# Two GNN layers over a 10000 x 10000 adjacency: features of 14 instead of 16 column blocks held through the first pass, nine raw tiles instead of seven

## The chip, the cores and the metric

The kernel runs on one core of one Trainium2 chip. The metric is the device time of one execution in microseconds. "PE" is the matrix engine (TensorE), "PEld" its weight loads, "DVE" VectorE, "ACT" ScalarE, "POOL" GpSimd, "SP" the queue of SyncE, which here issues the loads of the adjacency.

## The reference, cut to what matters

```
h  = relu(layernorm(x))                                   # 10000 x 128
x1 = x + relu(adj @ (items @ Wi.T + bi) + h @ Wu.T + bu)  # first layer
h2 = relu(layernorm(x1))
A  = adj + I;  d = rowsum(A) ** -0.5
out = x1 + d[:, None] * (A @ (d[:, None] * (h2 @ W.T + b)))   # second layer
```

Everything is float32. The adjacency is dense in memory, 400 MB, and both layers need all of it. The second layer's features s = d * (h2 @ W.T + b) of a row block exist only when the first layer of that block is done, which takes a whole row of the adjacency.

## The kernel before

**Tiles.** Rows and columns are cut into 20 blocks of 512 (the last has 272). The row block b is the width of a product (512 columns on PE, 272 in the last block); a column block g is two **units** of two 128-row chunks each. One unit of a full block is a raw tile `adj_sb` of 128 x 1024 float32, 512 KB in one load. The last column block is one full unit and an "edge" unit of 16 rows.

**Products in three parts.** A unit is split: ACT rounds the raw tile to a high part (`round_up`, line 535, into `adj_high`), and VectorE or GpSimd subtracts to get the low part (`take_low`, line 757 on DVE, 425 on POOL, into `adj_low`). Features are split likewise (`h_high`, `h_low` for the first layer, `s_high`, `s_low` for the second). A chunk then takes three products: high by high, high by low (both line 885), low by high (line 892). In the first blocks some units are "native": they go to PE unsplit (line 876). Four high and four low tiles rotate (RING). DVE units of the first pass get their high part a second time in PSUM (`copy_up`, line 542), from which DVE subtracts.

**Two passes.** The first pass goes through all row blocks b = 0 to 19 and for each through all 20 column blocks, 40 units. It builds the first layer (bank z1) and the row sums (DVE, lines 769, 775, 778, into the PSUM bank `acc`). A column block whose second features are already known and held, g < known(b) = min(b, HELD), is also multiplied by them, into bank z2, while it is in SBUF: six products a chunk instead of three. These sums go to DRAM (`part_dram`). The second pass reads, for each b, only the column blocks from known(b) to 19 again and does the second layer with them: 216 column blocks, 432 units. The order of the column blocks within a row block is worked out by `column_blocks`, which spreads blocks of three and of six products evenly, a new one first.

**What HELD sets.** `s_high` and `s_low` have room for HELD = 16 column blocks. Second features of later blocks (16 to 18) are written to DRAM in the first pass and brought back into the space of `h_high`, which is used up at the end of the first pass (`fill_room`, `load_s`; the space is `room`). In the second pass's first block ACT copies each into `h_high` (line 661) and DVE makes its low part (line 846), after the units named in BACK. The rest of that space takes x1 and part sums that the second pass will need (27 transfers of 256 KB at the end of the first pass); what finds no place is loaded during the second pass from POOL's queue.

**What RAW sets.** Raw tiles rotate through RAW = 7 slots. SP issues the loads in order, and the load of a unit waits until the unit RAW places before it is used up:

```
if t.at >= RAW:
    before = PLAN[t.at - RAW]
    if before.phase == 1:
        sp.wait_ge(row_sums, 2 * before.at + 2)
    if before.split:
        sp.wait_ge(highs_made, before.n + 1)
        wait_low(sp, before)
    else:
        sp.wait_ge(natives_used, before.n + 1)
sp.dma_start(raw(t), adj_of(t)).then_inc(raw_in[t.slot], 16)
```

**The block's turn.** When row block b begins, PE may not write z1 before ACT has taken the last block's sum out of it. ACT does that at the fourth unit, k = 3: it first rounds the units k = 0 to 2 of the new block, then copies half of the row sums (`half_of_sums`, line 557, after the last row sum of the old block), then takes z1 (`take_z`, line 566). DVE needs that half for `fold_sums` (line 761) before its first row sum of the new block. At k = 37 DVE runs `second_features` of the block before: the low part of s (line 740) and the x1 update (line 743). In the second pass DVE takes the sum of block b - 1 at k = 4 of block b (`take_sum`, line 820) and finishes it (`finish`, line 831) at k = 11, or, if blocks have under 12 units, at k = 3 of the block after.

Of the kernel before, what the change touches and what calls it, by code (L numbers as in the profile page):

```python
# [22 lines left out]
PACKED = 64 + EDGE  # L23
UNITS = 40
UNIT = 2 * BLOCK
RAW = 7
RING = 4
HELD = 16
AHEAD_OF_LOADS = 6
AHEAD = 3  # L30
DENSE = 7
NATIVES = [8, 7, 6, 5, 4, 3, 2, 1, 1, 1, 0, 0, 0, 0, 0, 0, 0, 0, 0, 0]
NATIVE_ORDER = list(range(18, 10, -1))
BACK = (7, 17, 27)
SCRATCH = 1024
LN_EPS = 1e-5

# [5 lines left out]
def landed(n):  # L43
    return 16 * n
# [16 lines left out]
def known(b):  # L61
    return min(b, HELD)

# [6 lines left out]
class Unit:  # L70
# [32 lines left out]
    @property  # L103
    def slot(self):
        return self.at % RAW

    @property
    def loads(self):
        return self.at // RAW + 1

# [16 lines left out]
def column_blocks(b):  # L127

    last = [b - 1 if 1 <= b <= HELD else 0]
    left = [g for g in range(BLOCKS) if g not in last]  # L130
    fresh = [g for g in left if g >= known(b)]
    first = ([g for g in fresh if g in native_blocks(b)] or fresh)[:1] if b else []
    left = [g for g in left if g not in first]
    share = sum(lead(b, g) for g in left) / len(left)
    out, have = list(first), 0
    for i in range(len(left)):
        best = min(left, key=lambda g: (abs(have + lead(b, g) - share * (i + 1)), g))
        left.remove(best)
        have += lead(b, best)
        out.append(best)  # L140
    return out + last
# [49 lines left out]
SECOND_PASS = [[t for t in PLAN if t.phase == 2 and t.b == b] for b in range(BLOCKS)]  # L191
ROOMS = [2 * g + k for g in column_blocks(LAST) if LAST - HELD < g < LAST for k in range(2)]
S_ROOMS, X1_ROOMS, PART_ROOMS = ROOMS[:LAST - HELD], ROOMS[LAST - HELD::2], ROOMS[LAST - HELD + 1::2]
SUMMED = sum(t.phase == 1 for t in PLAN)
# [3 lines left out]
def gnn_two_layers(nc, x, adj_main, adj_edge, adj_rest, adj_corner, items, w_item_t, b_item, w_user_t, b_user,  # L198
                   w_out_t, b_out, out):
    ctx = ExitStack()  # L200
    with ctx:
        def sb(name, shape, dt=F32):
            return ctx.enter_context(nc.sbuf_tensor(name, shape, dt))
# [4 lines left out]
        def sem(name):  # L208
            return ctx.enter_context(nc.semaphore(name))

        x1_dram = nc.dram_tensor("x1_dram", (BLOCKS, P, CHUNKS * F), F32, kind="Internal").ap()
        part_dram = nc.dram_tensor("part_dram", (BLOCKS, F, BLOCK), F32, kind="Internal").ap()
        s_dram = nc.dram_tensor("s_dram", (BLOCKS - HELD, P, CHUNKS * F), F32, kind="Internal").ap()

# [3 lines left out]
        room = sb("room", [P, 2 * CHUNKS_OF_ALL * F])  # L218
        s_high = sb("s_high", [P, HELD * CHUNKS * F], F32R)
        s_low = sb("s_low", [P, HELD * CHUNKS * F], F32R)  # L220
        adj_high = [sb(f"adj_high{i}", [P, UNIT], F32R) for i in range(RING)]
        adj_low = [sb(f"adj_low{i}", [P, UNIT], F32R) for i in range(RING)]
        adj_sb = [sb(f"adj{i}", [P, UNIT]) for i in range(RAW)]

# [46 lines left out]
        edge_item_made = sem("edge_item_made")  # L271
        raw_in = [sem(f"raw_in{i}") for i in range(RAW)]
        highs_made = sem("highs_made")
# [48 lines left out]
        def raw_items(i):  # L322

            return item_tmp[i % len(item_tmp)]
# [46 lines left out]
        def second_at(e):  # L371

            return (s_high, s_low, e * CHUNKS * F) if e < HELD else (h_high, h_low, (e - HELD) * CHUNKS * F)
# [3 lines left out]
        def _(sp):  # L377
            for t in PLAN:
                if t.at < UNITS:
                    for i in items_ahead(t.at):  # L380
# [6 lines left out]
                        sp.dma_start(raw_items(i)[:, :], items[ITEMS[i]]).then_inc(items_in[i % len(item_tmp)], 16)  # L387
# [3 lines that stand above are left out]
# [84 lines left out]
        def _(act):  # L475
# [100 lines left out]
            def load_s(i):  # L576
                act.wait_ge(S["s_stored"], landed(i + 1))
                act.dma_start(room_of(S_ROOMS[i]), s_dram[i]).then_inc(s_in[i], 16)
# [68 lines left out]
            for b in range(BLOCKS):  # L647
                for k, t in enumerate(SECOND_PASS[b]):
                    if b == 0:
                        fill_room(UNITS + k)  # L650
                        if k == 3:
# [4 lines left out]
                            load_s(LAST - HELD - 1)  # L656
                        if k in BACK:
                            i = BACK.index(k)
                            act.wait_ge(s_in[i], landed(1))
# [15 lines left out]
        def _(dve):  # L675
# [83 lines left out]
            def fold_sums(e):  # L759
                dve.wait_ge(S["acc_half"], done(e))  # L760
                dve.tensor_tensor(fold[:, 0:width(e)], acc[:, 0:width(e)], fold[:, 0:width(e)], ALU.add).then_inc(
                    S["fold_made"], 1)
# [73 lines left out]
            for b in range(BLOCKS):  # L836
                units = SECOND_PASS[b]
                for k, t in enumerate(units):
                    if b == 0:
                        if k == 1:  # L840
                            fold_sums(LAST)
                        if k - 1 in BACK:
                            i = BACK.index(k - 1)
                            at = second_at(HELD + i)[2]
# [252 lines left out]
```

## Time and profile before

| | us |
|---|---|
| median of 3 runs | 2288.42 (2287.3 to 2289.92) |
| the profiled execution's own time | 2284.52 |
| its span, first to last instruction | 2282.7 |
| PE busy | 2234.7 (98%) |
| DVE busy | 2040.7 (89%) |
| ACT busy | 1646.2 (72%) |
| POOL busy | 991.5 (43%) |

The span leaves 1.8 us of the profiled execution outside of it, and this execution is 3.9 us under the median. A matmul's busy time overlaps the next one's, so the pace of PE is read from start to start. The first pass runs from 9 to 1697 us of the span, the second from there to its end.

### The profile page before, as it was taken

What the parts mean: (1) busy time and instruction counts of PE and PEld (TensorE: products, weight loads), DVE (VectorE), ACT (ScalarE), POOL (GpSimd) and SP (SyncE); (2) the same over time, 40 slices, a digit from 0 to 9 for tenths busy, and PEclk for the clock granted to TensorE, in tenths of its full rate; (3) what the DMA queues carried; (4) which work ended last, traced back from release to release, by engine and by line L of the source; (5) the groups of instructions that cost most, each with busy time, mean ns of one, the idle gap of its engine ahead of it and who ended that gap; (6) DMA issues with size and microseconds to landing.
All of it is one profiled execution on the core that took longest, in us unless ns stands there. A gap on an engine that the chain in (4) does not pass through costs nothing.

```text
span 2282.7 us, 32521 instructions
## 1 busy us (share of the span) xinstructions
PE 2234.7 (98%) x10117; PEld 1799.9 (79%) x10117; DVE 2040.7 (89%) x3050; ACT 1646.2 (72%) x1930; POOL 991.5 (43%) x554
## 2 busy tenths in 40 slices
PE   7899999999999999999999999999999999999998
PEld 4566777787788888787888888888897888888887
DVE  7999999899999999879888787878779999899998
ACT  6666666677887877766767676666668777777776
POOL 6665776685556556555454454545430000000000
PEclk9999999999999999999999999999999999999999
DMA  9888888777787777666676666667699999999997
GB/s 383 326 302 312 284 288 305 266 281 270 275 270 267 262 246 259 226 228 224 221 252 212 213 221 201 226 200 232 190 360 365 406 399 392 398 395 397 385 382 282
DMA packets 196653, 662.20 MB, mean 290 GB/s; under 512 B 22576, under 2 KB 23520, under 8 KB 196480
## 3 DMA queue, kind: packets, MB, share of 16 engines
q1 hardware_dynamic: 175808, 620.25, 76.2%
q10 hardware_dynamic: 18144, 31.74, 3.9%
q0 software_dynamic: 2528, 8.14, 0.9%
q8 instruction: 80, 1.31, 0.2%
q14 instruction: 93, 0.76, 0.1%
HBM read 641.94 MB, written 16.01 MB: 288 GB/s over the span
## 4 chain that ended last, share of the span: by engine, by line
PE 76%; DVE 10%; issue 6%; DMA 3%; ACT 2%; POOL 1%; SPq 0%; ACTq 0%; DVEq 0%; POOLq 0%
PE z L885 47%; PE z L892 24%; DVE acc L775 4%; DMA adj<-in_adj_main 3%; DVE adj_low L757 2%; PE z L876 2%; POOL adj_low L425 1%; ACT ps_high L542 1%; PE ps_x L942 1%; ACT adj_high L535 1%; DVE x L720 1%; PE ps_x L907 1%; PE ps_x L929 1%; PE ps_x L927 1%; PE ps_x L928 1%
## 5 line engine op out<-in xcount | busy, mean ns | idle before, releaser
L535 ACT ACTIVATE adj_high<-adj 128x1024 fp32r<-128x1024 f32 (+1 forms) x1116 | 1134.8, 1037 | 321.9 <-PE z L885 98.7
L425 POOL TENSOR_TENSOR adj_low<-adj,adj_high 128x1024 fp32r<-128x1024 f32 (+1 forms) x373 | 876.0, 2355 | 668.5 <-ACT adj_high L535 652.6
L775 DVE TENSOR_TENSOR acc<-acc,adj 128x512 f32<-128x512 f32 (+1 forms) x1492 | 905.3, 674 | 2.2
L885 PE MATMUL z<-adj_high,h_high 128*128 128x512 f32 (+1 forms) x1688 | 668.2, 397 | 18.7 <-POOL h_low L418 9.3
L885 PE MATMUL z<-adj_high,h_low 128*128 128x512 f32 (+1 forms) x1688 | 648.5, 385 | 0.0
L892 PE MATMUL z<-adj_low,h_high 128*128 128x512 f32 (+1 forms) x1688 | 517.1, 388 | 14.3 <-POOL adj_low L425 8.1
L757 DVE TENSOR_TENSOR adj_low<-adj,ps_high 128x1024 fp32r<-128x1024 f32 (+2 forms) x351 | 404.5, 1152 | 138.6 <-ACT ps_high L542 91.3
L757 DVE TENSOR_TENSOR adj_low<-adj,adj_high 128x1024 fp32r<-128x1024 f32 (+1 forms) x412 | 485.7, 1212 | 36.5 <-ACT adj_high L535 26.1
L885 PE MATMUL z<-adj_high,s_high 128*128 128x512 f32 (+1 forms) x1280 | 492.2, 385 | 1.2 <-ACT r_t L566 1.2
L885 PE MATMUL z<-adj_high,s_low 128*128 128x512 f32 (+1 forms) x1280 | 490.6, 384 | 0.0
L542 ACT ACTIVATE ps_high<-adj 128x1024 fp32r<-128x1024 f32 (+2 forms) x351 | 341.1, 972 | 169.8 <-DVE adj_low L757 122.2
L885 PEld LDWEIGHTS z<-adj_high,h_high 128*128 128x128 f32 x1688 | 318.2, 188 | 92.7 <-issue 12.8
L892 PE MATMUL z<-adj_low,s_high 128*128 128x512 f32 (+1 forms) x1280 | 388.2, 384 | 0.3 <-DVE adj_low L757 0.3
L892 PEld LDWEIGHTS z<-adj_low,h_high 128*128 128x128 f32 x1688 | 311.9, 188 | 90.0 <-POOL adj_low L425 18.0
L885 PEld LDWEIGHTS z<-adj_high,h_low 128*128 128x128 f32 x1688 | 318.3, 189 | 65.8 <-issue 6.7
L885 PEld LDWEIGHTS z<-adj_high,s_high 128*128 128x128 f32 x1280 | 240.3, 188 | 49.4 <-ACT r_t L566 1.4
L885 PEld LDWEIGHTS z<-adj_high,s_low 128*128 128x128 f32 x1280 | 240.3, 188 | 47.5
L892 PEld LDWEIGHTS z<-adj_low,s_high 128*128 128x128 f32 x1280 | 238.0, 188 | 49.1 <-DVE adj_low L757 1.6
L466 POOL DMA_DIRECT2D out_dram<-normed x21 | 11.6, 551 | 341.7 <-DVE normed L831 339.8
L462 POOL DMA_DIRECT2D room<-part_dram x6 | 3.2, 538 | 200.5 <-DVE r_t L820 200.5
L876 PE MATMUL z<-adj,s_high 128*128 128x512 f32 x176 | 79.6, 594 | 3.2 <-ACT r_t L566 3.2
L876 PE MATMUL z<-adj,s_low 128*128 128x512 f32 x128 | 61.2, 612 | 2.1 <-ACT r_t L566 2.1
(82 smaller groups left out, 990.3 us busy)
## 6 DMA issues: line engine op xcount, KB each, us to landing
adj<-in_adj_main SPq DMA_DIRECT2D x1146, 512.0 KB, 5.2
adj<-in_adj_rest SPq DMA_DIRECT2D x46, 272.0 KB, 3.7
x_in<-in_x ACTq DMA_DIRECT2D x40, 256.0 KB, 5.2
x_dram<-x ACTq DMA_DIRECT2D x20, 256.0 KB, 2.9
out_dram<-normed POOLq DMA_DIRECT2D x19, 256.0 KB, 5.6
part_dram<-part ACTq DMA_DIRECT2D x18, 256.0 KB, 2.2
room<-x_dram ACTq DMA_DIRECT2D x14, 256.0 KB, 5.8
room<-part_dram ACTq DMA_DIRECT2D x13, 256.0 KB, 5.4
```

The source lines that it names most:

```text
L425: pool.tensor_tensor(low(t), raw(t), high(t).bitcast(F32), ALU.subtract).then_inc(pool_lows, 1)
L535: act.activation(high(t), raw(t), ACT.Copy).then_inc(highs_made, 1)
L542: act.activation(high_in_psum(t).bitcast(F32R), raw(t), ACT.Copy).then_inc(psum_highs, 1)
L720: last = dve.scalar_tensor_tensor(out=x1[0:rows, lo:hi], in0=x1[0:rows, lo:hi], scalar=0.0, in1=x_in[0:rows, lo:hi], op0=ALU.max, op1=ALU.add)
L757: dve.tensor_tensor(low(t), raw(t), known_high, ALU.subtract).then_inc(lows_made, 1)
L775: dve.tensor_tensor(acc[:, at], acc[:, at], raw(t)[:, at], ALU.add).then_inc(row_sums, 1)
L876: last = pe.matmul(z[:, 0:w], chunk(whole_of(t.g), j % CHUNKS)[0:t.rows, :], raw(t)[:, i * w:(i + 1) * w], start=starts and i == 0, stop=e ...
L885: last = pe.matmul(z[:, 0:w], chunk(features[k], first + i)[0:t.rows, :], high(t)[:, i * w:(i + 1) * w], start=starts and i == 0 and k == ...
L892: last = pe.matmul(z[:, 0:w], chunk(features[0], first + i)[0:t.rows, :], low(t)[:, i * w:(i + 1) * w], start=False, stop=ends and i == le ...
L907: last = pe.transpose(ps_t[:, c * P:c * P + rows], chunk(src, c)[0:rows, :], ident[0:rows, 0:rows])
L927: pe.matmul(mix_of(c, rows), fold[:, at], one_bi[:, :], start=True, stop=False)
L928: pe.matmul(mix_of(c, rows)[:, 1:1 + F], r_t[:, at], wi[:, :], start=False, stop=False)
```

## The change

Three numbers change: RAW from 7 to 9, HELD from 16 to 14, BACK from (7, 17, 27) to (5, 10, 15, 20, 25). Two raw tiles take 8 KB a partition, and two column blocks of `s_high` and `s_low` give back 8 KB.

```
-RAW = 7
+RAW = 9
 RING = 4
-HELD = 16
+HELD = 14
...
-BACK = (7, 17, 27)
+BACK = (5, 10, 15, 20, 25)
```

From HELD it follows that known(b) is 14 from row block 14 on. In the first pass one column block loses its products with s in row block 15, and two in each of the blocks 16 to 19: nine in all, 36 chunks with three products each. The second pass has 225 column blocks and 450 units; its blocks 15 to 19 have 12 units each instead of 10, 8, 8, 8, 8. The blocks 0 to 14 of the first pass keep their order. Features 14 to 18, five instead of three, go to DRAM and back. The used-up space takes 21 transfers of x1 and part sums instead of 27, and POOL's queue loads 18 in the second pass instead of 12.

SP's queue at the start of the first pass, with tile numbers: `adj0` to `adj8` are the raw slots, the `in_items` rows are the item features of the first layer that are loaded between them. Here the eighth raw load stands first with a sign.

```order
 L387 DMA x1<-in_items 128x512
 L397 DMA adj6<-in_adj_main 128x1024
-L397 DMA adj0<-in_adj_main 128x1024
+L397 DMA adj7<-in_adj_main 128x1024
 L387 DMA part<-in_items 128x512
-L397 DMA adj1<-in_adj_main 128x1024
-L397 DMA adj2<-in_adj_main 128x1024
+L397 DMA adj8<-in_adj_main 128x1024
+L397 DMA adj0<-in_adj_main 128x1024
```

The loads stand in the same order; the first one that goes to a slot already used is the tenth instead of the eighth, and each later one takes the slot of the unit nine places back.

DVE near the end of row block 15 of the first pass: 757 and 775 are a unit's low part and row sums, 740 and 743 the `second_features` of block 14.

```order
 L778 TENSOR_TENSOR acc<-acc,adj 128x1024
 L757 TENSOR_TENSOR adj_low<-adj,ps_high 128x1024
-L775 TENSOR_TENSOR acc<-acc,adj 128x512 x4
-L757 TENSOR_TENSOR adj_low<-adj,ps_high 128x1024
-L775 TENSOR_TENSOR acc<-acc,adj 128x512 x2
-L740 TENSOR_TENSOR s_low<-normed,s_high 128x512
+L775 TENSOR_TENSOR acc<-acc,adj 128x512 x2
 L743 SCALAR_TENSOR_TENSOR x<-normed,d_sb,x 128x128 x4
 L775 TENSOR_TENSOR acc<-acc,adj 128x512 x2
```

The low part of s (740) is gone there and one block later; the edge unit stands two units later, so the unit ahead of 743 has moved to before it (the rows further up have it with a +).

DVE in the first block of the second pass, after the row sums are folded (761): 846 is the low part of a feature that came back.

```order
 L761 TENSOR_TENSOR fold<-acc,fold 128x272
-L757 TENSOR_TENSOR adj_low<-adj,adj_high 128x1024 x7
+L757 TENSOR_TENSOR adj_low<-adj,adj_high 128x1024 x5
 L846 TENSOR_TENSOR h_low<-room,h_high 128x512
-L757 TENSOR_TENSOR adj_low<-adj,adj_high 128x1024 x4
+L757 TENSOR_TENSOR adj_low<-adj,adj_high 128x1024 x5
+L846 TENSOR_TENSOR h_low<-room,h_high 128x512
+L757 TENSOR_TENSOR adj_low<-adj,adj_high 128x1024
 L699 TENSOR_SCALAR deg<-ps_x 128x2
```

Two of the five restored low parts now stand ahead of the degrees (699), where one of three stood.

## Rows read from the trace of the kernel before

**Rows 1.** Windows: first-pass blocks 3, 14, 16, second-pass blocks 1, 8.

```profile
core 0: us, PE busy (x) PEld busy (x) DVE busy (x) ACT busy (x) POOL busy (x), PEclk, DMA share, GB/s
...
226.70:299.60 72.90, 71.16 (x291) 51.09 (x292) 70.96 (x121) 48.10 (x60) 48.66 (x25) 1.00 0.82 292
...
1137.90:1234.80 96.90, 96.22 (x443) 79.92 (x443) 81.65 (x130) 67.46 (x81) 49.17 (x25) 1.00 0.67 223
...
1333.60:1435.00 101.40, 101.40 (x468) 84.52 (x467) 81.23 (x130) 68.10 (x80) 49.27 (x25) 1.00 0.64 213
...
1757.20:1808.30 51.10, 51.10 (x229) 42.26 (x228) 47.56 (x45) 41.27 (x42) 1.31 (x2) 1.00 1.02 400
2057.50:2089.50 32.00, 32.00 (x145) 26.50 (x144) 29.74 (x30) 25.76 (x27) 0.54 (x1) 1.00 1.01 389
```

**Rows 2.** PE timeline (start us, us, instruction, xcount): first products of neighbouring units, blocks 11, 19.

```profile
938.75 0.39 PE L885 MATMUL z<-adj_high,h_high 128*128 128x512 f32 x1
...
941.47 0.39 PE L885 MATMUL z<-adj_high,h_high 128*128 128x512 f32 x1
...
1653.96 0.29 PE L885 MATMUL z<-adj_high,h_high 128*128 128x272 f32 x1
...
1655.46 0.29 PE L885 MATMUL z<-adj_high,h_high 128*128 128x272 f32 x1
```

**Rows 3.** ACT timeline, turn from block 5 to 6; in brackets idle time and its releaser.

```profile
448.53 1.03 ACT L542 ACTIVATE ps_high<-adj 128x1024 fp32r<-128x1024 f32 x1 [5.11 <-DMA adj<-in_adj_main]
```

**Rows 4.** SP's waits, 440 to 442.3 us: us in total, times, longest.

```profile
SPq L396 <- PE z L876: 5.0, 2, 3.7
```

**Rows 5.** SP's loads issued from 436 to 446 us: durations, first and last start.

```profile
L397 SPq DMA_DIRECT2D adj<-in_adj_main x6: 327/328/427, 436.4 to 445.4; - x6
```

**Rows 6.** DVE timeline at the turns 2 to 3, 5 to 6, 6 to 7.

```profile
224.75 1.22 DVE L757 TENSOR_TENSOR adj_low<-adj,ps_high 128x1024 fp32r<-128x1024 f32 x1 [2.64 <-ACT ps_high L542]
...
449.60 1.22 DVE L757 TENSOR_TENSOR adj_low<-adj,ps_high 128x1024 fp32r<-128x1024 f32 x1 [3.00 <-ACT ps_high L542]
...
528.66 1.22 DVE L757 TENSOR_TENSOR adj_low<-adj,ps_high 128x1024 fp32r<-128x1024 f32 x1 [3.02 <-ACT ps_high L542]
```

**Rows 7.** PE timeline: the starts of blocks 3, 6, 7.

```profile
226.72 3.70 PE L876 MATMUL z<-adj,s_high 128*128 128x512 f32 x8 [1.73 <-ACT r_t L566]
...
451.56 5.40 PE L876 MATMUL z<-adj,s_low 128*128 128x512 f32 x8 [2.08 <-ACT r_t L566]
...
530.63 0.70 PE L876 MATMUL z<-adj,s_high 128*128 128x512 f32 x1 [0.76 <-ACT r_t L566]
```

**Rows 8.** PE's waits in blocks 1 to 7: us in total, times, longest.

```profile
PE z L892 <- POOL adj_low L425: 3.3, 4, 1.2
```

**Rows 9.** Windows after the stalls that end at 451.56 and 949.14 us, columns as in Rows 1.

```profile
451.00:456.00 5.00, 4.44 (x7) 1.88 (x8) 4.71 (x8) 4.51 (x7) 2.36 (x1) 0.66 0.43 165
...
951.00:954.20 3.20, 3.20 (x9) 2.48 (x8) 3.17 (x10) 2.96 (x4) 2.39 (x1) 0.52 0.59 200
```

**Rows 10.** A window at the start of the second pass, columns as in Rows 1.

```profile
1705.00:1712.00 7.00, 6.92 (x36) 5.30 (x35) 4.85 (x6) 4.24 (x4) 0.00 (x0) 1.00 1.03 409
```

**Rows 11.** DVE timeline: `second_features` in block 14, then in block 17.

```profile
1222.28 2.58 DVE L740 TENSOR_TENSOR s_low<-normed,s_high 128x512 fp32r<-128x512 f32 x1
1224.78 1.13 DVE L743 SCALAR_TENSOR_TENSOR x<-normed,d_sb,x 128x128 f32<-128x128 f32 x4
...
1522.56 2.98 DVE L743 SCALAR_TENSOR_TENSOR x<-normed,d_sb,x 128x128 f32<-128x128 f32 x4
```

**Rows 12.** PE timeline: the starts of blocks 12, 13, 15.

```profile
949.14 0.50 PE L885 MATMUL z<-adj_high,h_high 128*128 128x512 f32 x1 [2.08 <-ACT r_t L566]
...
1043.62 0.50 PE L885 MATMUL z<-adj_high,h_high 128*128 128x512 f32 x1 [2.06 <-ACT r_t L566]
...
1234.82 0.50 PE L885 MATMUL z<-adj_high,h_high 128*128 128x512 f32 x1 [0.69 <-ACT r_t L566]
```

**Rows 13.** The restored features' low parts: ns, minimum, median, maximum; first and last start.

```profile
L846 DVE TENSOR_TENSOR h_low<-room,h_high x3: 677/682/684, 1708.0 to 1736.9; 128x512 fp32r<-128x512 f32 x3
```

## The prediction

> **What bounds the kernel now.** I read the windows row block by row block first, because the share over the whole span (PE 98%, DVE 89%) mixes stages with different limits. From block 16 of the first pass on PE is busy all the time, 101.40 of 101.40 us, while DVE is at 81.23, and the transfers at 0.64 of their engines; in the second pass PE is busy all the time too, 51.10 of 51.10, but with the transfers at 1.02 and 400 GB/s [rows 1]. In the early blocks both PE and DVE are nearly full: in block 3 PE is busy 71.16 and DVE 70.96 of 72.90 us [rows 1]. So time can be won only where PE stands still, and in the early blocks only if DVE gains as well. The second view is therefore PE's timeline at the starts of blocks, the third what ACT, DVE and SP did in the same microseconds.
>
> At the turn from block 5 to 6 PE waits 2.08 us for ACT to take z1 [rows 7]. ACT is late because it must first round the units k = 0 to 2 of the new block, and it waited 5.11 us for the raw tile of k = 2 [rows 3]. DVE meanwhile stood idle for 3.00 us, for the high part of the same unit [rows 6]. That load was late because SP could not issue it: in the two microseconds before it SP waited 5.0 us (the two waits began earlier) for native products on PE, which still held the slots seven places back [rows 4]. The turns 2 to 3 and 6 to 7 look alike: DVE idle 2.64 and 3.02 us [rows 6], PE 1.73 and 0.76 us [rows 7].
>
> **The change, part by part.**
>
> *Products moved.* A unit with both layers takes 12 products and starts 941.47 - 938.75 = 2.72 us after its neighbour, so 0.227 us a product; at 272 columns 1655.46 - 1653.96 = 1.50 us, 0.125 us a product [rows 2]. Nine column blocks of four chunks lose three products each in the first pass: 108 in all, 12 in block 15, 24 each in blocks 16 to 18, 24 narrow ones in block 19. That is 84 x 0.227 + 24 x 0.125 = 22.0 us less in the first pass. The second pass does the same 108 at the same pace: 22.0 us more. Since PE is the bound at both places [rows 1], the two cancel. The 18 units that are read again bring rounding and low parts, which lie under the products: for 38 such units ACT is busy 41.27 and DVE 47.56 us of PE's 51.10 [rows 1]. A block of 12 units carries one `take_sum` and one `finish`, as one of 8 does, so DVE's load per unit falls at the end. Term: 0.
>
> *Transfers of these units.* The fastest stretch moves 409 GB/s [rows 10]; 512 KB (524,288 bytes) at this pace takes 1.28 us, and PE needs six products, 1.36 us. With POOL's six further loads of 256 KB, the second-pass blocks 7 to 9 carry two each that they did not have: in block 8 that adds 524,288 bytes in 32.0 us, 16 GB/s, to 389 [rows 1], so 405, still under 409. Term: 0. If 400 were the ceiling instead, these three blocks (about 96 us) would stretch by 405/400, 1.2 us: that is the upper bound. The Trainium skill, "DMA: Bandwidth & Descriptors", section "Where 436 GB/s comes from", says that between HBM and SBUF the HBM side binds at about 358 GB/s per core. By that figure a unit would take 1.46 us against 1.36, and 18 more of them 1.9 us of the sum. The trace disagrees: 400 GB/s over 51 us with PE never idle, and 409 at the most; the rows decide.
>
> *Nine raw tiles.* A load now waits for the unit nine places back. For unit k = 2 of block 6 that is the one that k = 0 waits for now, and k = 0 was issued at 436.4 us, the first in its window [rows 5]. The tile landed at about 448.5, when ACT went on [rows 3]. Issued nearly six microseconds earlier, it is there before ACT asks, and the whole 5.11 us wait goes. What is late next is DVE's last row sum of the old block, and it ended 3.00 us before its next instruction [rows 6], early enough for PE. So 2.08 us go at this turn. They take something with them: after this stall the granted clock is 0.66 over 5 us, between the levels 2.4 and 1.2 GHz, so 0.34 x 5 = 1.7 us of PE's time were lost [rows 9]. The turn 6 to 7 gives 0.76. At the turn 2 to 3 PE would give 1.73, and then there are PE's waits for POOL's low parts, 3.3 us in four [rows 8], two of which I expect to shrink: the fifth unit of blocks 3 and 4, where POOL's layer-norm step waits for DVE's (`ln_start` at k = 3), which starts late because the turn was late. But in block 3 DVE is 97% busy, and there PE cannot gain more than DVE does, 2.64 us [rows 6]. I take 2.6. Sum: 2.6 + 2.1 + 1.7 + 0.7 = 7.1 us less. Bounds: nothing, if DVE only shifts its waits; at most 1.73 + 3.3 + 2.08 + 1.7 + 0.76 = 9.6. From block 8 to 14 nothing changes: where PE waits there (2.08 us at block 12, 2.06 at 13) [rows 12], it is ACT behind DVE, with the raw tile long there. For block 0 I count nothing.
>
> *Four lighter blocks.* A block has 78 chunks of three products and 12 more for each held column block, so blocks 15 to 18 now have 402, as block 14 has, instead of 414 and 426. After block 14 PE waits 0.69 us at the turn [rows 12]; at the heavy block 16 PE is never idle [rows 1]. But in the new blocks DVE no longer makes a low part of s: 2.58 + 1.13 = 3.71 us in block 14 against 2.98 in block 17, where 743 comes alone [rows 11]. That is 0.73 us off the DVE work which the turn waits for, as much as the wait. Term: 0; bounds 0 and 4 x 0.69 = 2.8 us.
>
> *Restoring five features.* Two more copies on ACT and two more low parts of 0.68 us on DVE [rows 13]. They fall in a stretch where DVE is busy 4.85 and ACT 4.24 of 7.00 us [rows 10], waiting for transfers. Term: 0; without that cover 2 x 0.68 = 1.4 us. The two further stores lie in blocks with the transfers at 0.64 [rows 1].
>
> The sum is -7.1 us: 2284.5 - 7.1 = 2277.4 for an execution like the profiled one. That one is 3.9 us under the median, so against the median of 2288.4 I forecast 2281.3.
>
> **The rivals.**
>
> *DVE takes the gain back.* For it: DVE is at 97% in block 3, and its own waits for PE and POOL are not touched. Against it: three turns alone leave it 8.7 us idle [rows 6]. Then only what the clock and half of the turns cost comes back: about -3 us, 2285.4. Nothing at all (the wait merely moves from the raw tile to the last row sum) is 2288.4, the case in which the deeper ring does not do what it says.
>
> *The lighter blocks stall (the other side).* The turns into blocks 16 to 19 have no wait now. If DVE is as far behind as at block 12, each costs 2.08 us, and the clock falls after it: 0.52 over 3.2 us, 1.5 us more [rows 9, 12]. Four times 3.6 is 14.4; less 7.1, the time is 2295.7. It decides once the four waits together pass what the early turns give, so from about 1.8 us each. Against it: with 402 products the wait was 0.69, and DVE has less to do than then.
>
> *The transfers become the bound in the second pass.* As worked out above, at most +1.2: 2282.5. Speaking against it: PE's 51.10 of 51.10 at 400 GB/s.
>
> **How the numbers follow.** The forecast, 4.6 to 9.6 us off, so 2278.8 to 2283.8, has 0.58. DVE or nothing: 0.25. Stalls in the lighter blocks: 0.10. The transfers: 0.03. More than the bound, since other waits in blocks 1 to 7 may shrink too: 0.04. A change under 0.2% (4.6 us) can hardly be told from none by a measurement of this kernel. Faster: 0.58 + 0.03 + 0.04 = 0.65; same 0.25; slower 0.10. The range from 2276.5 to 2290.0 holds the first two cases, the third rival and part of the last.
>
> **What the profile of the changed kernel would show.** Right: at the starts of blocks 3, 6 and 7 ACT no longer waits for a raw tile ahead of taking z1, DVE has no idle of 2.6 to 3 us there, and the clock stays up near block 6; first-pass blocks 16 to 18 last about 96 us, the second-pass blocks 15 to 18 somewhat over 15 (66 products at 0.227), with PE busy throughout. Wrong: new waits of PE for ACT at the starts of blocks 16 to 19; PE waiting for high or low parts in the second pass while ACT waits for transfers; or blocks 1 to 7 that are as long as before with DVE busy all the time. A second pass that grows by more than 22 us, or a first that shrinks by less than 22, would show the step that failed.

## The result, and the profile after

The changed kernel takes 2269.63 us (median of 4 runs, 2267.99 to 2269.88); the kernel before, beside it, 2288.19 us (2287.3 to 2289.92). The ratio is 0.9916, 95% interval 0.9899 to 0.9934: faster by 18.6 us, and below the forecast range. The profiled execution of the changed kernel took 2269.8 us (span 2267.9), 14.7 less than that of the kernel before.

The lengths of the stages, each from PE's first product in a block to its first product in another (from the PE timeline, as in [rows 7, 12]), say where the 14.8 us of span went:

| us | before | after | difference |
|---|---|---|---|
| start and block 0 | 84.7 | 84.4 | -0.3 |
| blocks 1 to 7 | 525.7 | 513.7 | -12.0 |
| blocks 8 to 14 | 624.4 | 624.4 | 0.0 |
| blocks 15 to 19 | 462.8 | 442.1 | -20.7 |
| second pass, block 0 | 59.6 | 58.5 | -1.1 |
| second pass, blocks 1 to 14 | 467.2 | 467.1 | -0.1 |
| second pass, blocks 15 to 19, to the last product | 49.7 | 72.0 | +22.3 |
| after the last product | 8.7 | 5.8 | -2.9 |

First the windows of the changed kernel: block 3, 5 us from the start of block 6, block 16, then three of the second pass (its start, blocks 8 and 15).

```profile
core 0: us, PE busy (x) PEld busy (x) DVE busy (x) ACT busy (x) POOL busy (x), PEclk, DMA share, GB/s
...
221.69:293.88 72.19, 71.08 (x292) 51.08 (x291) 70.92 (x121) 47.92 (x60) 48.66 (x25) 1.00 0.84 300
441.35:446.35 5.00, 5.00 (x16) 2.83 (x15) 4.83 (x16) 4.31 (x5) 2.41 (x2) 1.00 0.92 342
...
1318.70:1414.94 96.24, 96.24 (x444) 79.94 (x443) 81.02 (x129) 67.07 (x79) 49.23 (x25) 1.00 0.67 228
1671.00:1678.00 7.00, 7.00 (x37) 5.95 (x36) 6.55 (x8) 4.81 (x6) 0.00 (x0) 1.00 1.03 410
...
2023.33:2055.33 32.00, 32.00 (x144) 26.49 (x143) 29.57 (x30) 25.15 (x26) 1.62 (x3) 1.00 1.02 403
2190.21:2205.89 15.68, 15.68 (x72) 12.97 (x71) 14.89 (x18) 12.57 (x14) 0.54 (x1) 1.00 1.00 370
```

Block 16 lasts 96.24 us with PE busy throughout, and second-pass block 15, now of 12 units, 15.68 us, busy throughout as well. Second-pass block 8 takes the same 32.00 us as in [rows 1] at 403 instead of 389 GB/s. The clock at the start of block 6 is 1.00, where [rows 9] had 0.66.

The turn from block 5 to 6, the timeline of the changed kernel (of ACT, DVE and PE the instructions that belong to the turn):

```profile
start us, us, engine line op out<-in xcount [idle before <-releaser]
...
436.75 1.88 DVE L775 TENSOR_TENSOR acc<-acc,adj 128x512 f32<-128x512 f32 x3
...
438.66 0.60 ACT L557 ACTIVATE fold<-acc 128x512 f32<-128x512 f32 x1 [1.31 <-DVE acc L775]
...
440.17 0.60 ACT L566 ACTIVATE r_t<-z 128x512 f32<-128x512 f32 x1 [0.91 <-PE z L892]
...
441.35 1.88 PE L876 MATMUL z<-adj,s_low 128*128 128x512 f32 x4
```

Where ACT waited 5.11 us for a raw tile [rows 3], it now stands ready for DVE's last row sum (which ends at 436.75 + 1.88 = 438.63) and then for PE's last product of the old block. PE goes on without a gap. The starts of blocks 3, 7, 12 and 13, PE timeline of the changed kernel:

```profile
221.69 1.02 PE L876 MATMUL z<-adj,s_high 128*128 128x512 f32 x2
...
518.64 1.45 PE L876 MATMUL z<-adj,s_high 128*128 128x512 f32 x3
...
936.83 0.50 PE L885 MATMUL z<-adj_high,h_high 128*128 128x512 f32 x1 [2.06 <-ACT r_t L566]
...
1031.32 0.50 PE L885 MATMUL z<-adj_high,h_high 128*128 128x512 f32 x1 [2.07 <-ACT r_t L566]
```

The early turns have lost their waits [rows 7], those into blocks 12 and 13 have kept theirs [rows 12].

Now the view that the prediction had not drawn: ACT's waits for raw tiles over all of blocks 1 to 7 (us in total, times, longest), before and after.

```profile
ACT ps_high L542 <- DMA adj<-in_adj_main: 33.3, 20, 5.1
ACT adj_high L535 <- DMA adj<-in_adj_main: 31.0, 18, 6.7
ACT ps_high L542 <- DMA adj<-in_adj_edge: 6.1, 5, 2.5
```

```profile
ACT adj_high L535 <- DMA adj<-in_adj_main: 4.7, 5, 1.3
ACT ps_high L542 <- DMA adj<-in_adj_main: 3.7, 4, 2.5
```

That is 70.4 us in 43 waits before, spread over seven blocks, and 8.4 in 9 after. PE's waits in the same blocks, in the same columns, before (without the row of [rows 8]) and after:

```profile
PE z L876 <- ACT r_t L566: 5.3, 4, 2.1
PE z L892 <- DVE adj_low L757: 5.1, 9, 1.8
...
PE z L885 <- ACT adj_high L535: 0.8, 2, 0.6
PE z L885 <- DVE x L743: 0.2, 1, 0.2
```

```profile
PE z L892 <- DVE adj_low L757: 3.2, 6, 1.1
PE z L892 <- POOL adj_low L425: 1.8, 3, 0.6
PE z L876 <- ACT r_t L566: 0.7, 1, 0.7
PE z L885 <- ACT adj_high L535: 0.6, 1, 0.6
```

With the row of [rows 8], 14.7 us before and 6.3 after: 4.6 less for ACT's taking of z1, 1.9 less for DVE's low parts, 1.5 less for POOL's, 0.4 less for the rest. With 1.7 for the clock behind block 6's start that is 10.1 of the 12.0. The other 1.9 us are not idle time, for all of PE's idle time in these blocks, short gaps included, falls by only 8.2 us. They lie in what the view counts as busy (in block 1 alone 67.23 us before and 66.16 after, windows below). There the records of neighbouring products overlap, so a product that starts a little late shows no gap. Which products these are was not traced.

### The profile page after: what moved, and what is told of

The parts are those of the page before. It is cut to its first block, busy times and chain, and to the rows that moved or that the text cites. A ratio compares the mean times of both kernels' runs of the same rounds, so it can differ in the third digit from the quotient of the medians.

```text
span 2267.9 us, 32624 instructions
## 1 busy us (share of the span) xinstructions
PE 2231.0 (98%) x10117; PEld 1800.0 (79%) x10117; DVE 2060.3 (91%) x3068; ACT 1658.9 (73%) x1948; POOL 993.2 (44%) x560
## 3 DMA queue, kind: packets, MB, share of 16 engines
q8 instruction: 80, 1.31, 0.2%
## 4 chain that ended last, share of the span: by engine, by line
PE 78%; DVE 10%; issue 6%; DMA 3%; ACT 2%; POOL 1%; SPq 0%; ACTq 0%; DVEq 0%; POOLq 0%
PE z L885 48%; PE z L892 24%; DVE acc L775 5%; DVE adj_low L757 3%; DMA adj<-in_adj_main 2%; PE z L876 2%; PE ps_x L907 1%; PE ps_x L942 1%; DVE x L743 1%; POOL adj_low L425 1%; ACT ps_high L542 1%; PE ps_x L927 1%; PE ps_x L929 1%; PE ps_x L928 1%; DVE x L720 1%
## 5 line engine op out<-in xcount | busy, mean ns | idle before, releaser
L885 PE MATMUL z<-adj_high,h_high 128*128 128x512 f32 (+1 forms) x1848 | 729.5, 396 | 18.2 <-ACT adj_high L535 12.5
L885 PE MATMUL z<-adj_high,h_low 128*128 128x512 f32 (+1 forms) x1848 | 709.6, 385 | 0.0
L892 PE MATMUL z<-adj_low,h_high 128*128 128x512 f32 (+1 forms) x1848 | 565.0, 387 | 12.1 <-POOL adj_low L425 8.6
L885 PE MATMUL z<-adj_high,s_high 128*128 128x512 f32 (+1 forms) x1120 | 430.6, 385 | 0.7 <-ACT r_t L566 0.7
L885 PE MATMUL z<-adj_high,s_low 128*128 128x512 f32 (+1 forms) x1120 | 429.3, 384 | 0.0
L885 PEld LDWEIGHTS z<-adj_high,h_high 128*128 128x128 f32 x1848 | 348.2, 188 | 99.5 <-issue 13.7
L885 PEld LDWEIGHTS z<-adj_high,h_low 128*128 128x128 f32 x1848 | 348.4, 189 | 71.2 <-issue 6.2
L892 PE MATMUL z<-adj_low,s_high 128*128 128x512 f32 (+1 forms) x1120 | 339.3, 384 | 0.0
L885 PEld LDWEIGHTS z<-adj_high,s_high 128*128 128x128 f32 x1120 | 210.3, 188 | 42.6 <-ACT r_t L566 0.9
L876 PEld LDWEIGHTS z<-adj,s_high 128*128 128x128 f32 x176 | 33.1, 189 | 34.0 <-issue 31.1
```

Of the source, the lines that this page charges most:

```text
L876: last = pe.matmul(z[:, 0:w], chunk(whole_of(t.g), j % CHUNKS)[0:t.rows, :], raw(t)[:, i * w:(i + 1) * w], start=starts and i == 0, stop=e ...
L885: last = pe.matmul(z[:, 0:w], chunk(features[k], first + i)[0:t.rows, :], high(t)[:, i * w:(i + 1) * w], start=starts and i == 0 and k == ...
L892: last = pe.matmul(z[:, 0:w], chunk(features[0], first + i)[0:t.rows, :], low(t)[:, i * w:(i + 1) * w], start=False, stop=ends and i == le ...
```

## The experiments

All ratios are to the kernel before, run beside each kernel on the same chip. In the table that follows the experiments, all are cut into stages.

**Theory.** The deeper ring gives the gain, by letting ACT run without waits for raw tiles in blocks 1 to 7; HELD only moves work. Rivals: a part comes from the lighter blocks or from the second pass; or more slots would give more.

**Which of the two numbers.** HELD 14 with the old ring:

```
-HELD = 16
+HELD = 14
-BACK = (7, 17, 27)
+BACK = (5, 10, 15, 20, 25)      # RAW stays 7
```

> Undoes one part: HELD 14 and five restores stay, the ring goes back to seven raw tiles. Ring theory (the deeper ring won about 12 us in row blocks 1 to 7, the moved products cancel, the end of the second pass won about 3 us): blocks 1 to 7 last as long as before (block 8 starts near 610 us), the time is 2283 to 2287. Rival (the lighter late blocks and the longer second-pass blocks made the gain, the ring little): 2269 to 2274.

Measured: 2284.8 us against 2285.8, ratio 0.9994 (0.9984 to 1.0003). Blocks 1 to 7 last 527.7 us, and ACT waits 76.6 us there for raw tiles. HELD alone changes nothing that can be measured in the whole; the 12.0 us in blocks 1 to 7 are the ring's. The 2.9 us at the end are not: the time after the last product is 5.7 us here, with seven tiles, so they come with HELD 14. In this execution they are hidden by blocks 1 to 7, which were 2.0 us longer than in that of the kernel before, in the same order of column blocks; so a single execution with seven tiles gives the ring's part to within about 2 us, 12.0 or 14.0. HELD 16 with a deeper ring, the ring alone, was not run.

**How many slots.** HELD 14 with one slot more:

```
-RAW = 9
+RAW = 8                         # HELD 14 as in the changed kernel
```

> HELD 14 with eight raw tiles, one slot given up. Ring theory: part of the 12 us of blocks 1 to 7, the time lies between that with seven and that with nine, 2271 to 2282; if one slot more is enough to have the third unit's tile there at the turns, it is within 2 us of nine tiles, 2268 to 2272. Rival (the ring does little): same as with seven and with nine, 2269 to 2274.

Measured: 2271.82 us, 0.9938 (0.9923 to 0.9953); blocks 1 to 7 last 514.2 us, 0.5 more than with nine. ACT's waits for raw tiles there are 18.0 + 17.2 = 35.2 us, four times those with nine slots, and PE notices almost nothing:

```profile
ACT adj_high L535 <- DMA adj<-in_adj_main: 18.0, 18, 4.4
ACT ps_high L542 <- DMA adj<-in_adj_main: 17.2, 17, 2.4
```

**HELD 15 and RAW 8**, the exchange of half the size:

```
-RAW = 7
+RAW = 8
-HELD = 16
+HELD = 15
-BACK = (7, 17, 27)
+BACK = (6, 12, 18, 24)
```

> Eight raw tiles paid for with one held column block (HELD 15, four restores). If the moved products cancel, it stands within 3 us of HELD 14 with eight tiles. If fewer held blocks cost time in the second pass, it is 3 us or more faster than that; if the lighter late blocks or the longer last blocks gain time, 3 us or more slower.

Measured: 2268.96 us, 0.9925 (0.9908 to 0.9942), level with the changed kernel, and 2.9 us under HELD 14 with eight tiles, just within the 3 us expected. Against the changed kernel the span is 1.3 us less, and 1.6 are block 12, where the clock did not fall after the same stall (last section); without that there is nothing between the two.

**HELD 12 and RAW 11**, the exchange carried on:

```
-RAW = 9
+RAW = 11
-HELD = 14
+HELD = 12
-BACK = (5, 10, 15, 20, 25)
+BACK = (3, 6, 9, 12, 15, 18, 21)
```

> The same trade two steps on: eleven raw tiles, HELD 12, seven restores. If the ring's gain is used up with nine and the products cancel: 2267 to 2272. If depth goes on paying: 2260 to 2266. If the second pass, which reads 16 more units than with HELD 14 on top, comes to be bound by transfers: over 2274, with PE waiting there for ACT and ACT for transfers.

Measured: 2275.56 us, 0.9954 (0.9939 to 0.9968). Blocks 1 to 7 last 513.7 us as with nine slots, though ACT now waits only 0.3 us for raw tiles there. The time lies where the third case was expected (over 2274), but not for its reason: in the whole second pass PE waits 0.3 us, and from block 1 on that pass grew by 571.8 - 539.1 = 32.7 us, no more than its 132 further products. What was lost stands at the turns of the blocks that became lighter; the start of block 16 in the PE timeline of this kernel:

```profile
1306.37 0.50 PE L885 MATMUL z<-adj_high,h_high 128*128 128x512 f32 x1 [1.31 <-ACT r_t L566]
```

The turns into blocks 14, 15, 17 and 18 have the same wait, 1.31 or 1.32 us. At HELD 14 those into 14 and 15 have 0.70 us, and those into 16 to 18 no idle time of PE that the trace lists. The difference, 5.1 us, is nearly all of the 5.2 by which the span is longer. So the rival that ended on the other side, stalls in lighter blocks, is a real mechanism, seen at HELD 12 and not at 14; HELD 13 was not run.

**Are the waits left at blocks 12 and 13 ACT's order?** At these turns PE waits for `take_z`, which stands behind the rounding of k = 0 to 2. First try, in all blocks and in the first of the second pass (cut):

```
-                    if k == 3 and b:
+                    if k == 2 and b:
                         half_of_sums(b - 1)
                         take_z(b - 1)           # z2's part stays at k == 3
...
```

> The changed kernel with the turn made earlier: ACT halves the row sums and takes z1 after two units of the new block instead of three, and z2 after three as now. If the waits left at the starts of blocks 12 to 15 and of the second pass (2.2, 2.2, 0.9, 0.9 and 0.9 us, plus about 1.6 us at the half clock after the first) come from ACT rounding the third unit before it takes z1, they go: 2260 to 2264, and blocks 11 to 14 last 88 to 96 us as their products want. If they come from DVE's last row sums alone, nothing changes: 2267 to 2271.

> The kernel before (seven tiles, HELD 16) with the same earlier turn, so that z1 is no longer taken behind a raw tile that lands late. If the ring's 12 us in blocks 1 to 7 were all waits at the turns, these blocks last about 514 us instead of 526 and the time is 2264 to 2270. If only PE's three waits at the starts of blocks 3, 6 and 7 and the clock behind one go (6 us) and DVE still waits for the late tile, they last 518 to 522 us: 2271 to 2277. If the late tile only moves its wait from z1 to the third unit, about 525 us there, and just the late turns gain: 2276 to 2281.

> Eight tiles, HELD 15, with the earlier turn: the candidate for the fastest. If late turns are all that HELD 15 had over HELD 14, it gains less from the earlier turn than HELD 14 does and both end within 1.5 us of each other, 2260 to 2264. If fewer held blocks cost time elsewhere, this one stays 2 us or more ahead.

Measured: 2297.57 us, 1.0047 (1.0032 to 1.0062), on the changed kernel; 2299.74, 1.0063 (1.0045 to 1.0081), on the kernel before; 2292.48, 1.0025 (1.0015 to 1.0036), on HELD 15. All three expectations missed, on the wrong side, by 19 to 28 us beyond the longest times that they gave. Against the changed kernel its early-take version loses 19.5 us in blocks 1 to 7, 5.6 in 8 to 10 and 4.8 in 15 to 19, and wins 2.7 in 11 to 14. The turn from block 8 to 9 in the timeline of that version (its lines from 566 on carry higher numbers: 763 is the low part, 781 the row sums, 898 low by high) shows what happens at one turn:

```profile
696.85 0.60 ACT L557 ACTIVATE fold<-acc 128x512 f32<-128x512 f32 x1 [1.76 <-DVE acc L781]
699.30 0.60 ACT L566 ACTIVATE r_t<-z 128x512 f32<-128x512 f32 x1 [1.85 <-PE z L898]
...
700.85 1.22 DVE L763 TENSOR_TENSOR adj_low<-adj,ps_high 128x1024 fp32r<-128x1024 f32 x1 [4.03 <-ACT ps_high L542]
...
710.46 0.73 PE L898 MATMUL z<-adj_low,h_high 128*128 128x512 f32 x2 [1.53 <-DVE adj_low L763]
```

ACT is ahead of DVE and PE here, so it now waits 1.76 us for the row sums and 1.85 for PE with the `copy_up` of k = 2 behind it. DVE, which used to make that low part during this wait, stands idle for 4.03 us, runs late through the row sums and layer-norm statistics of the next units, and PE waits 1.53 us for the low part of k = 4. The wait was moved to a place where more hung on it. That the other turns lose in the same way is argued from this one.

**Second try: leave DVE's copy in front.**

In all blocks whose unit k = 2 is DVE's (there the two calls no longer stand at k == 3):

```
                     if by_vector(t):
                         copy_up(t)
+                        if k == 2 and b > 1:
+                            half_of_sums(b - 1)
+                            take_z(b - 1)
                     if t.split:
                         round_up(t)
```

In blocks 12 and 13 only (nor there), with the half of the sums ahead of the copy:

```
                     if by_vector(t):
+                        if k == 2 and b in (12, 13):
+                            half_of_sums(b - 1)
                         copy_up(t)
+                        if k == 2 and b in (12, 13):
+                            take_z(b - 1)
```

The third of these runs is the latter on HELD 15 and RAW 8.

> The changed kernel with ACT's half_of_sums and take_z moved, in blocks whose unit k = 2 belongs to DVE, to between that unit's copy_up and its round_up (from block 2's successor on; elsewhere they stay at k = 3). Theory after the early take's miss: the turn's wait can be shortened without a price if DVE's copy of k = 2 stays ahead of z1. At the turns 11 to 12 and 12 to 13 half_of_sums then starts where round_up of k = 2 now starts, 0.95 us sooner, PE's two waits fall from 2.06 to about 1.1 us, and the stretch at half clock behind the first goes (1.5 us): span 2267.9 - 3.4 = 2264.5, blocks 11 and 12 together 181 us instead of 184.5, all other blocks within 0.3. Rival: round_up of k = 2 is now the late one, and PE waits for it or DVE for the chain behind it: early blocks longer by 1 us each as with the early take, span 2275 or more.

> The changed kernel with, in blocks 12 and 13 alone, half_of_sums ahead of the copy_up of k = 2 (into the 0.56 us in which ACT waits for DVE there) and take_z between that copy_up and round_up. Theory: PE's two waits fall by 1.4 us each, from 2.06 to about 0.7, and the half clock (1.5 us) goes: span 2267.9 - 4.3 = 2263.6, blocks 11 and 12 together 180.2 us, all else unchanged. Rival: half_of_sums waits for DVE's last row sum there and pushes copy_up back, DVE's low part of k = 2 is late, and the blocks behind lose what the turn wins, span 2266 to 2269.

> HELD 15 and RAW 8 with the same two turns. With HELD 15 alone the span was 2266.6 and block 12, which had no half clock there, 92.9 us. Theory: blocks 11 and 12 come to the same 180.2 us, so 2266.6 - 2.7 = 2263.9, level with the 14-and-9 version within 1 us. Rival: HELD 15 keeps a lead of 1 us or more of its own, 2262.5 or less.

Measured: 2266.17 us, 0.9914 (0.9899 to 0.9929), for the first, span 2264.4 where 2264.5 was expected; blocks 11 and 12 last 181.0 us. One point missed: blocks 3, 4 and 6 became 0.9 to 1.0 us longer each and block 8 0.4, while block 7 (1.5) and blocks 13 to 18 (0.2 to 0.9) became shorter. These nearly cancel, so that the whole span came out as expected is partly luck. The second, 2265.87 us, 0.9912 (0.9897 to 0.9927), has span 2263.7 where 2263.6 was expected, blocks 11 and 12 together 180.3 us. On HELD 15: 2267.04, 0.9918 (0.9901 to 0.9934), span 2265.3 where 2263.9 was expected, so HELD 15 is no better. The turn into block 12 in the timeline of the second version:

```profile
932.88 0.58 ACT L557 ACTIVATE fold<-acc 128x512 f32<-128x512 f32 x1
...
934.51 0.58 ACT L566 ACTIVATE r_t<-z 128x512 f32<-128x512 f32 x1
934.61 1.22 DVE L762 TENSOR_TENSOR adj_low<-adj,ps_high 128x1024 fp32r<-128x1024 f32 x1 [1.10 <-ACT ps_high L542]
...
935.14 0.50 PE L890 MATMUL z<-adj_high,h_high 128*128 128x512 f32 x1 [0.64 <-ACT r_t L566]
```

The half of the sums fits into the time in which ACT waits for DVE anyway, DVE's wait for the copy is 1.10 us as in the changed kernel, and PE waits 0.64 us instead of 2.06. This is the fastest kernel of the study, 3.8 us under the changed kernel's median and 4.2 in span; the two were not run beside each other, and their ratios (0.9912 and 0.9916) lie within each other's intervals, so the stages, 184.5 against 180.3 us for blocks 11 and 12, carry this reading.

**The end.** `finish(LAST - 1)` behind the loop, as in the kernel before, tells what it is worth that the longer last block can hold it:

```
-                        if k == 11:
+                        if k == 11 and b < LAST:
                             ...
-            if len(SECOND_PASS[LAST]) < 12:
-                finish(LAST - 1)
+            finish(LAST - 1)
```

> The changed kernel with one step of its end put back as the kernel before has it: the last-but-one block is finished behind the last unit instead of ahead of it. If that step is where the end of the second pass won its time, the stretch from the last product to the end grows from 5.8 us by 1 to 3: 2270.5 to 2272.5. If not, 2269 to 2270.

Measured: 2270.36 us, 0.9931 (0.9916 to 0.9946), between the two expected ranges, so the whole time does not decide. The time after the last product is 6.73 us instead of 5.78, about 1.0 of the 2.9 us, just under the 1 to 3 that were expected if this step made the gain. Of the rest, 1.84 are in the last rows of the timeline of the kernel before, a pause of POOL between its last two stores for which the trace names no releaser:

```profile
2278.17 0.54 POOL L466 DMA_DIRECT2D out_dram<-normed  x1 [3.02 <-DVE normed L831]
2280.55 0.51 POOL L466 DMA_DIRECT2D out_dram<-normed  x1 [1.84 <-issue]
```

In the changed kernel the two follow without a pause (the early take on the kernel before has it too, 1.83 us, and no trace with HELD 15 or less has it; its cause stays open):

```profile
2264.82 1.04 POOL L466 DMA_DIRECT2D out_dram<-normed  x2 [3.03 <-DVE normed L831]
```

All kernels by stage, from their profiled executions; the last column is ACT's waits for raw tiles in blocks 1 to 7.

| HELD, RAW, variant | blocks 1 to 7 | 8 to 10 | 11 to 14 | 15 to 19 | second pass from block 1 | span | ACT for raw |
|---|---|---|---|---|---|---|---|
| 16, 7 (before) | 525.7 | 248.7 | 375.7 | 462.8 | 516.9 | 2282.7 | 70.4 |
| 14, 7 | 527.7 | 248.7 | 375.7 | 442.7 | 539.3 | 2284.5 | 76.6 |
| 14, 8 | 514.2 | 248.7 | 375.7 | 442.1 | 539.1 | 2269.3 | 35.2 |
| 14, 9 (after) | 513.7 | 248.7 | 375.7 | 442.1 | 539.1 | 2267.9 | 8.4 |
| 15, 8 | 514.0 | 248.7 | 374.1 | 453.3 | 526.5 | 2266.6 | 36.4 |
| 12, 11 | 513.7 | 248.7 | 367.1 | 422.9 | 571.8 | 2273.1 | 0.3 |
| 16, 7, early take | 533.2 | 254.4 | 373.0 | 464.3 | 516.8 | 2295.8 | 48.5 |
| 14, 9, early take | 533.2 | 254.3 | 373.0 | 447.0 | 539.1 | 2296.0 | 5.6 |
| 15, 8, early take | 529.3 | 254.4 | 373.0 | 453.8 | 526.5 | 2288.8 | 31.0 |
| 14, 9, between | 515.0 | 249.4 | 370.4 | 441.5 | 539.1 | 2264.4 | 6.2 |
| 14, 9, half first at 12, 13 | 513.7 | 248.7 | 371.7 | 442.2 | 539.1 | 2263.7 | 6.9 |
| 15, 8, half first at 12, 13 | 514.3 | 248.7 | 371.7 | 453.0 | 526.5 | 2265.3 | 37.6 |
| 14, 9, late finish | 513.7 | 248.7 | 375.7 | 442.1 | 538.9 | 2268.6 | 13.4 |

## Why the prediction was wrong

The mechanism was right, its size was not. **The step that failed is the term "Nine raw tiles", forecast as -7.1 us with a bound of -9.6, and measured as -12.0 in blocks 1 to 7.** By groups of blocks (lengths from one first product to the next):

- Blocks 5 and 6 (the turns into 6 and 7, and the clock): forecast 2.1 + 1.7 + 0.7 = 4.5, measured 77.45 - 74.27 = 3.18 and 79.07 - 77.29 = 1.78, 5.0 in all. This part held.
- Blocks 2 to 4 (the turn into 3, and the low parts in 3 and 4): forecast 2.6, measured 1.87 + 0.70 + 1.30 = 3.9. The cap at the 2.64 us of one idle stretch of DVE, because "in block 3 DVE is 97% busy, and there PE cannot gain more than DVE does", did not hold.
- Block 1: forecast nothing, measured 70.14 - 67.27 = 2.87. Block 7: 0.3.

Two readings stand behind this. The first is that three turns were looked at and the blocks between them were not: 70.4 us of ACT's waits for raw tiles lie all over blocks 1 to 7. In block 1 alone ACT waits 22.5 us for them before and 5.6 after, and PE waits 2.7 us for low parts before and 1.1 after. The second is the cap: one stretch of DVE's idle time was taken for all that DVE could give. It had more, in idle time and in busy time that was waiting. The windows of before (blocks 1, 2 and 4), then of after:

```profile
84.71:154.85 70.14, 67.23 (x260) 45.26 (x261) 68.68 (x119) 41.95 (x53) 43.59 (x23) 1.00 0.85 301
...
154.85:226.72 71.87, 69.09 (x276) 47.94 (x275) 68.08 (x120) 46.44 (x59) 45.02 (x24) 1.00 0.88 308
...
299.61:374.11 74.50, 72.78 (x309) 54.26 (x309) 72.77 (x121) 50.14 (x62) 53.08 (x27) 1.00 0.80 287
```

```profile
84.42:151.69 67.27, 66.16 (x259) 45.55 (x260) 66.14 (x118) 41.79 (x53) 43.49 (x23) 1.00 0.86 309
...
151.69:221.69 70.00, 69.12 (x277) 48.09 (x276) 68.96 (x121) 46.14 (x58) 44.57 (x24) 1.00 0.88 313
...
293.88:367.08 73.20, 72.24 (x308) 54.38 (x307) 71.52 (x121) 50.09 (x62) 53.51 (x27) 1.00 0.80 293
```

Over blocks 2 to 4 (block 3 in [rows 1] and above) DVE's idle time fell by 3.5 us, from 7.5 to 4.0, and its busy time by 0.4. In block 1 it was idle for 1.5 us before and gained mostly in busy time, 66.14 instead of 68.68 us; some 0.6 of that is the edge of the window, since the row copy that opens the block begins ahead of it after the change. The rest is in `second_features`. The four x1 updates (743) near the end of that block, DVE and POOL in the timeline of before, and then of after:

```profile
144.90 2.85 POOL L425 TENSOR_TENSOR adj_low<-adj,adj_high 128x1024 fp32r<-128x1024 f32 x1 [5.74 <-ACT adj_high L535]
145.44 3.25 DVE L743 SCALAR_TENSOR_TENSOR x<-normed,d_sb,x 128x128 f32<-128x128 f32 x4
```

```profile
144.42 1.13 DVE L743 SCALAR_TENSOR_TENSOR x<-normed,d_sb,x 128x128 f32<-128x128 f32 x4
...
147.18 4.77 POOL L425 TENSOR_TENSOR adj_low<-adj,adj_high 128x1024 fp32r<-128x1024 f32 x2 [3.24 <-ACT adj_high L535]
```

The same four instructions take 3.25 us when they start during POOL's subtraction, and the first alone 2.47, until 145.44 + 2.47 = 147.91, just after POOL's end (144.90 + 2.85 = 147.75). After the change POOL stands idle from 147.18 - 3.24 = 143.94 to 147.18, and they take 1.13. The low part of s ahead of them takes 0.2 us more, so 1.9 us of the block's busy time are gone. In block 4 it is that low part itself (740), before and after, that POOL's subtraction held up for longer before (POOL ends at 363.98 + 2.36 = 366.34 us) than after (356.00 + 2.36 = 358.36):

```profile
364.31 2.58 DVE L740 TENSOR_TENSOR s_low<-normed,s_high 128x512 fp32r<-128x512 f32 x1
```

```profile
358.00 0.91 DVE L740 TENSOR_TENSOR s_low<-normed,s_high 128x512 fp32r<-128x512 f32 x1
```

[Rows 11] had the same pair of values in sight (2.58 + 1.13 against 2.98 for 743), and the prediction took them for the cost of the instructions. The Trainium skill ("SBUF — State Buffer", section "SBUF: two separate sides") says that a DVE operation with two inputs in SBUF and a GpSimd operation that reads SBUF exclude each other for a whole instruction, and the trace agrees: 2.47 us for the first of the four, to the end of POOL's. How much of this reached PE was not tested by itself.

The other steps:

- **Products moved, 0: right in sum, with a remainder.** Measured -20.7 and +22.3 for the forecast -22.0 and +22.0. The blocks 15 to 19 gave 1.3 us less than their products; that is what **four lighter blocks** cost at most, forecast 0 within 0 to 2.8, though not by the stalls at the turns that the bound stood for: about 0.5 of it is block 19, and block 16, with PE busy throughout, gave 101.40 - 96.24 = 5.16 where 24 products are 5.45.
- **Transfers, 0: right.** Second-pass block 8 carries 403 GB/s in 32.00 us; the forecast was 405. Blocks 1 to 14 of the second pass are 0.1 us shorter. (POOL's six further loads fall one in block 7, two each in 8 and 9 and one in 10, not two each in 7 to 9; the reading for block 8 stands.) Beside the page that the prediction weighed, the Trainium skill has "HBM Reference", section "Specifications (TRN2)", by which a core that streams alone measures about 425 GB/s; the trace, with 403 and 410 GB/s, agrees with that in lying well above 358.
- **Restoring five features, 0: right.** Second-pass block 0 became 1.1 us shorter. With eight slots or more, the early take apart, it took 58.4 to 59.4 us, with seven 59.6 and 60.2. This gain may go with the ring, too, but 0.2 us between single executions do not show it.
- **The end, not in the sum: -2.9 us,** taken apart above.
- **From the profile to the median.** The forecast added 3.9 us because the profiled execution of before lay that much under its median. That did not carry over: the profiled execution of after, 2269.8 us, stands 0.2 above its median. With seven tiles 13 runs of the kernel before went from 2282.48 to 2290.16, and 10 of HELD 14 from 2281.34 to 2286.53; every version with eight or more tiles and the order of before or a cured turn stayed within 3.0 us over 4 runs. The spread may come from the ring as well, but this does not settle it: the 4 runs of the kernel before beside the changed kernel stayed within 2.6 us, too, and HELD 15 with the early take, with eight tiles, spread over 7.7 us in 10 runs.

So the 11.7 us between 2281.3 and 2269.6 are 4.9 of the ring term, 3.9 + 0.2 = 4.1 from the profiled executions to the medians, 2.9 at the end, and small differences of both signs. The rival "DVE takes the gain back" is refuted: DVE gained with PE.

## What to carry to other kernels

When a ring is made deeper, add up every wait for its tiles on every engine that reads them, over the whole stage, before pricing one or two stalls; some of the waits that do not reach PE directly come back to it as late low parts. The last slot that pays is the one that hides the waits from the bound (here the eighth: 35.2 us of ACT's waits were left, and PE felt 0.5 us of them), not the one that ends them. Before an engine's instruction is moved ahead on its queue, name what stands behind it: `take_z` ahead of a copy, in all blocks, cost 28 us of span; just behind that copy, in fewer blocks, it won 3.5.

## What the runs showed of the hardware

**Busy time of DVE includes waiting behind POOL.** The x1 update took 3.25 us for four beside a POOL subtraction and 1.13 us without; the low part of s took 2.58 us beside most of one and 0.91 beside the end of one.

**The clock after a stall of about 2 us is not settled by the stall's length.** Windows about 2 us behind the stalls at blocks 12 and 13 (2.06 and 2.07 us) of the changed kernel, and of HELD 14 with RAW 8 (2.07 and 2.08):

```profile
938.83:942.03 3.20, 3.20 (x10) 2.56 (x9) 3.17 (x12) 2.83 (x3) 2.40 (x1) 0.56 0.71 220
...
1033.32:1036.52 3.20, 3.20 (x16) 2.66 (x15) 3.17 (x12) 2.83 (x3) 2.41 (x1) 1.00 0.82 241
```

```profile
939.20:942.40 3.20, 3.20 (x16) 2.65 (x15) 3.17 (x11) 2.86 (x4) 2.42 (x1) 1.00 0.75 222
1032.10:1035.30 3.20, 3.20 (x11) 2.53 (x10) 3.17 (x12) 2.88 (x3) 2.39 (x1) 0.61 0.65 209
```

Of the two levels, 1.2 and 2.4 GHz, the granted clock stayed at the higher one (1.00) in two of these windows and spent most of the other two at the lower (means of 0.56 and 0.61), behind stalls equal within 0.02 us and at the other turn in the second kernel. It costs 1.6 us: block 12 lasts 94.49 us with the fall and 92.88 without, block 13 95.84 and 94.22. Behind the 0.64 us that the last version leaves at this turn it stays at 1.00.
